# Depthwise convolution, gated experts and two batch norms on eight cores: GpSimd begins all halo transfers of a channel pair, ACT copies the rows below for both channels

### What is the reference?

```python
# x: (32, 256, 56, 56) float32; E = 4 experts, D = 64, COUT = 256, EPS = 1e-5
residual = x
y = conv_general_dilated(x, dw_w, (1, 1), padding=((1, 1), (1, 1)), feature_group_count=256)   # depthwise 3x3
y = relu(batchnorm(y, bn1_scale, bn1_bias))            # mean and variance over n, h, w
q = einsum('nchw,dc->ndhw', y, proj_w) + proj_b[None, :, None, None]
dist2 = sum(q * q, axis=1)[:, None] + sum(prototypes ** 2, axis=1)[None, :, None, None] \
        - 2.0 * einsum('ndhw,ed->nehw', q, prototypes)
weights = softmax(-abs(gamma) * dist2, axis=1)
expert_out = einsum('nchw,eoc->neohw', y, expert_w)
mixed = einsum('neohw,nehw->nohw', expert_out, weights)
out = relu(batchnorm(mixed, bn2_scale, bn2_bias) + residual)
```

### What does the change do?

All six halo transfers of a pair are now begun by GpSimd, behind its copy of the kept columns, on one semaphore. Before, GpSimd began the two corner transfers there, ACT the two short ends of the corners behind its copy of the rows below, and SyncE the last row and the last column right behind the patch load. ACT now copies the rows below of both channels in one instruction, and GpSimd copies none.

```diff
--- before.py
+++ after.py
@@ -273,9 +273,7 @@
         placed, placed_act, placed_dve = sem("placed"), sem("placed_kept_by_act"), sem("placed_kept_by_dve")
         patch_in = [sem(f"patch_loaded{i}") for i in range(X_SLOTS)]
         halo_in = [sem(f"halo_loaded{i}") for i in range(X_SLOTS)]
-        corner_in = [sem(f"corner_loaded{i}") for i in range(X_SLOTS)]
         cleared, cleared_pool, below_copied = sem("outside_cleared"), sem("outside_cleared_by_pool"), sem("below_copied")
-        below_copied_pool = sem("below_copied_by_pool")
         beside_copied = sem("beside_copied")
         conv_done, conv_kept, conv_measured = sem("conv_done"), sem("conv_kept"), sem("conv_measured")
         conv_out = [sem(f"conv_stored{i}") for i in range(STAGE_SLOTS)]
@@ -292,7 +290,7 @@
         out_stored = sem("out_stored")
 
         N_PARAMS = 10
-        HALO_LOADS, CORNER_LOADS = 16 * 4, 16 * 2
+        HALO_LOADS = 16 * 6
 
         def wait_cleared(engine, p):
 
@@ -301,23 +299,15 @@
             elif p < X_SLOTS:
                 engine.wait_ge(cleared_pool, p + 1 - X_SLOTS // 2)
 
-        def load_corner(queue, p):
-
-            s = p % X_SLOTS
+        def load_halo(queue, p):
+
+            s, across = p % X_SLOTS, len(TOP) // 2
             for h in range(2):
                 queue.dma_start(x_rows[CORNER_AT:QUAD:CORNER_STEP, s, h * GRID:(h + 1) * GRID - 1, 0:GRID_ROW - N],
                              x[p, CORNER_FROM:len(TOP), h].rearrange("o (y q) -> o y q", q=GRID_ROW)[:, 1:, N:]
-                             ).then_inc(corner_in[s], 16)
-
-        def load_corner_ends(queue, p):
-
-            s, across = p % X_SLOTS, len(TOP) // 2
+                             ).then_inc(halo_in[s], 16)
             queue.dma_start(x_ring[CORNER_LAST_ROW, s, :, DOWN:COLS - N], x_last_row[p, across - 2:across, :, N:]).then_inc(halo_in[s], 16)
             queue.dma_start(x_rows[CORNER_LAST_COL, s, :, GRID_ROW - N:], x_last_col[p, SIDE:]).then_inc(halo_in[s], 16)
-
-        def load_last(queue, p):
-
-            s = p % X_SLOTS
             queue.dma_start(x_ring[LAST_ROW, s, :, DOWN:], x_last_row[p]).then_inc(halo_in[s], 16)
             queue.dma_start(x_rows[BESIDE_LAST_COL, s, :, GRID_ROW - N:], x_last_col[p, 0:SIDE]).then_inc(halo_in[s], 16)
 
@@ -335,10 +325,6 @@
             sp.dma_start(place, taps_place).then_inc(place_in, 16)
             for p in range(1, X_SLOTS):
                 load_patch(p)
-            for p in range(X_SLOTS):
-                wait_cleared(sp, p)
-                load_corner_ends(sp, p)
-                load_last(sp, p)
             with nc.allow_non_contiguous_dma(reason="small parameters, once"):
                 sp.dma_start(proj_rows[:, :], proj).then_inc(params_in, 16)
                 sp.dma_start(proto_d[:, :], protoT).then_inc(params_in, 16)
@@ -357,7 +343,6 @@
                 if p + X_SLOTS < PAIRS:
                     sp.wait_ge(conv_done, p + 1)
                     load_patch(p + X_SLOTS)
-                    load_last(sp, p + X_SLOTS)
                 sp.wait_ge(conv_kept, p + 1)
                 sp.dma_start(conv[p], stage[:, p % STAGE_SLOTS, 0:SENT]).then_inc(conv_out[p % STAGE_SLOTS], 16)
             for stored in conv_out:
@@ -438,10 +423,8 @@
                 if p % BLOCK_PAIRS == 0:
                     pe.wait_ge(placed_act, PARTS // 2 + parts_by(p - 1))
                 pe.wait_ge(below_copied, p + 1)
-                pe.wait_ge(below_copied_pool, p + 1)
                 pe.wait_ge(beside_copied, p + 1)
                 pe.wait_ge(halo_in[s], HALO_LOADS * (p // X_SLOTS + 1))
-                pe.wait_ge(corner_in[s], CORNER_LOADS * (p // X_SLOTS + 1))
                 for j in range(COLS // SUB):
                     for h in range(2):
                         done = nc.tensor.matmul(psum[p % 2][h * POS:(h + 1) * POS, j * BANK:j * BANK + SUB],
@@ -519,30 +502,14 @@
                                     pattern=[[-1, P]], channel_multiplier=1).then_inc(ident_ready, 1)
 
 
-            def copy_below(p):
-                if p >= AHEAD + 1:
-                    pool.wait_ge(kept_copied, p - AHEAD)
-                wait_cleared(pool, p)
-                pool.wait_ge(patch_in[p % X_SLOTS], 16 * (p // X_SLOTS + 1))
-                nc.gpsimd.tensor_copy(x_ring[BELOW_AT:BELOW_AT + len(TOP), p % X_SLOTS, 1, 0:DOWN],
-                                      x_ring[BASE_AT:BASE_AT + len(TOP), p % X_SLOTS, 1, GRID_ROW:]).then_inc(below_copied_pool, 1)
-
-
             for p in range(X_SLOTS):
                 wait_cleared(pool, p)
-                load_corner(pool, p)
-            pool.wait_ge(ident_ready, 1)
-            for p in range(AHEAD):
-                copy_below(p)
-                pool.wait_ge(below_copied_pool, p + 1)
+                load_halo(pool, p)
             for p in range(PAIRS):
-                if p + AHEAD < PAIRS:
-                    copy_below(p + AHEAD)
-                    pool.wait_ge(below_copied_pool, p + AHEAD + 1)
                 pool.wait_ge(conv_kept, p + 1)
                 nc.gpsimd.tensor_copy(kept_columns(p)[:, 0], stage[:, p % STAGE_SLOTS, SENT:COLS]).then_inc(kept_copied, 1)
                 if p + X_SLOTS < PAIRS:
-                    load_corner(pool, p + X_SLOTS)
+                    load_halo(pool, p + X_SLOTS)
 
 
             pool.wait_ge(norm_ready, 2)
@@ -558,8 +525,8 @@
             def copy_below(p):
                 wait_cleared(act, p)
                 act.wait_ge(patch_in[p % X_SLOTS], 16 * (p // X_SLOTS + 1))
-                nc.scalar.activation(x_ring[BELOW_AT:BELOW_AT + len(TOP), p % X_SLOTS, 0, 0:DOWN],
-                                     x_ring[BASE_AT:BASE_AT + len(TOP), p % X_SLOTS, 0, GRID_ROW:], ACT.Copy
+                nc.scalar.activation(x_ring[BELOW_AT:BELOW_AT + len(TOP), p % X_SLOTS, :, 0:DOWN],
+                                     x_ring[BASE_AT:BASE_AT + len(TOP), p % X_SLOTS, :, GRID_ROW:], ACT.Copy
                                      ).then_inc(below_copied, 1)
 
             for p in range(AHEAD):
@@ -583,8 +550,6 @@
                                      ACT.Copy).then_inc(conv_kept, 1)
                 if p + AHEAD < PAIRS:
                     copy_below(p + AHEAD)
-                if p + X_SLOTS < PAIRS:
-                    load_corner_ends(act, p + X_SLOTS)
 
 
             nc.scalar.activation(root_of_one[:, :], ones[:, 0:1], ACT.Sqrt)
```

### Where does the old version spend its time?

The page is one execution under the profiler, slowest core; times in us unless marked ns, Lnnn a source line. Parts: engine busy times, 40 slices in busy tenths (PEclk is TensorE's granted clock), DMA queues, the critical chain, the costliest instruction groups (busy, mean ns, idle before and its releaser), DMA issues.

```text
span 1375.0 us, 18037 instructions; the slowest of 8 cores (1342.5 to 1375.0 us)
## 1 busy us (share of the span) xinstructions
PE 1038.6 (76%) x6344; PEld 742.3 (54%) x6344; DVE 1114.3 (81%) x1961; ACT 709.5 (52%) x744; POOL 587.4 (43%) x532
## 2 busy tenths in 40 slices
PE   4666666676677666666699999889999899979056
PEld 1222222232233232232399999789999789979033
DVE  7777777777777677777588888988888988898997
ACT  3555655556555555655455555445555355544015
POOL 7778777887778787878200000000000000000477
PEclk9889999989988999898799999999999999999578
DMA  6999999999999999999598888546665455543528
GB/s 182 318 317 317 304 319 315 316 313 316 311 299 301 313 320 315 312 312 304 191 269 257 254 246 254 189 151 206 207 207 190 151 197 183 184 154 122 210 82 338
DMA packets 110360, 345.43 MB, mean 251 GB/s; under 512 B 35712, under 2 KB 55360, under 8 KB 102080
## 3 DMA queue, kind: packets, MB, share of 16 engines
q1 hardware_dynamic: 97616, 338.66, 75.1%
q0 software_dynamic: 8192, 4.81, 1.7%
q10 hardware_dynamic: 4464, 0.83, 0.3%
HBM read 228.56 MB, written 115.61 MB: 250 GB/s over the span
## 4 chain that ended last, share of the span: by engine, by line
DVE 39%; DMA 31%; PE 11%; POOL 7%; ACT 4%; issue 4%; POOLq 2%; SPq 1%; ACTq 0%; DVEq 0%
DMA taps_x_kept_then_mixture<-in_x 30%; DVE taps_x_kept_then_mixture L782 13%; PE psum L447 9%; DVE taps_x_kept_then_mixture L776 9%; DVE q_norm L767 4%; POOL taps_x_kept_then_mixture L527 4%; ACT exps L614 2%; DVE stats L753 2%; POOLq L154 2%; DVE exp_total_inverse L774 1%; DVE distances L769 1%; DVE distance_beyond_nearest L771 1%; DVE gates L775 1%; DVE nearest L770 1%; DVE exp_total L773 1%
## 5 line engine op out<-in xcount | busy, mean ns | idle before, releaser
L447 PE MATMUL psum<-taps_x_kept_then_mixture 128*64 128x392 f32 x2048 | 428.9, 567 | 214.9 <-POOL taps_x_kept_then_mixture L527 121.5
L479 PE MATMUL psum<-xperts_projection_linear,n_conv_then_y_then_x_own 128*128 128x196 f32 x3136 | 552.9, 335 | 45.3 <-ACT n_conv_then_y_then_x_own L600 45.2
L479 PEld LDWEIGHTS psum<-xperts_projection_linear,n_conv_then_y_then_x_own 128*128 128x128 f32 x3136 | 524.5, 192 | 73.5 <-ACT n_conv_then_y_then_x_own L600 67.0
L447 PEld LDWEIGHTS psum<-taps_x_kept_then_mixture 128*64 128x64 f32 x2048 | 182.3, 153 | 421.4 <-issue 331.8
L527 POOL COPY taps_x_kept_then_mixture<-taps_x_kept_then_mixture 16x1344 f32<-16x1344 f32 x128 | 323.9, 2531 | 120.6 <-DMA taps_x_kept_then_mixture<-in_x 119.9
L667 DVE COPY taps_x_kept_then_mixture<-taps_x_kept_then_mixture 32x2688 f32<-32x2688 f32 x128 | 203.3, 1589 | 149.1 <-DMA taps_x_kept_then_mixture<-in_x 148.9
L552 POOL TENSOR_TENSOR ept_and_stats_then_x_own<-ept_and_stats_then_x_own,affine 128x1568 f32<-128x1568 f32 x4 | 38.3, 9598 | 634.3 <-DVE affine L730 621.7
L561 ACT ACTIVATE taps_x_kept_then_mixture<-taps_x_kept_then_mixture 16x1344 f32<-16x1344 f32 x128 | 169.2, 1322 | 210.0 <-DMA taps_x_kept_then_mixture<-in_x 209.7
L705 DVE BATCH_NORM_STATS2 ept_and_stats_then_x_own<-n_conv_then_y_then_x_own 128x6 f32<-128x392 f32 x512 | 252.4, 556 | 13.4 <-ACT n_conv_then_y_then_x_own L581 9.4
L600 ACT ACTIVATE n_conv_then_y_then_x_own<-n_conv_then_y_then_x_own,affine 128x1024 f32<-128x1024 f32 (+1 forms) x198 | 232.1, 1220 | 8.4 <-DMA n_conv_then_y_then_x_own<-conv_scratch 8.2
L581 ACT ACTIVATE n_conv_then_y_then_x_own<-psum 128x1568 f32<-128x1568 f32 x128 | 188.7, 1475 | 51.5 <-PE psum L447 46.0
(11 more groups left out here) (108 smaller groups left out, 429.6 us busy)
## 6 DMA issues: line engine op xcount, KB each, us to landing
taps_x_kept_then_mixture<-in_x SPq DMA_DIRECT2D x128, 784.0 KB, 13.9
conv_scratch<-n_conv_then_y_then_x_own SPq DMA_DIRECT2D x128, 688.0 KB, 13.7
n_conv_then_y_then_x_own<-conv_scratch SPq DMA_DIRECT2D x85, 1024.0 KB, 6.4
out<-taps_x_kept_then_mixture SPq DMA_DIRECT2D x16, 784.0 KB, 4.0
n_conv_then_y_then_x_own<-conv_of_last_columns SPq DMA_DIRECT2D x12, 1024.0 KB, 5.3
conv_of_last_columns<-taps_x_kept_then_mixture SPq DMA_DIRECT2D x11, 768.0 KB, 10.0
ept_and_stats_then_x_own<-in_x_own SPq DMA_DIRECT2D x7, 784.0 KB, 7.2
taps_x_kept_then_mixture<-in_x POOLq DMA_DIRECT2D x256, 18.0 KB, 6.5
```

The source lines that it names most:

```text
L447: done = nc.tensor.matmul(psum[p % 2][h * POS:(h + 1) * POS, j * BANK:j * BANK + SUB], taps_at[:, block % 2, 2 * (p % BLOCK_PAIRS) + h, :] ...
L479: done = nc.tensor.matmul(unit_psum(u)[:, t, 0:COLUMNS], y[:, u % CV_SLOTS, g, t * P:(t + 1) * P], weights[:, g, :], start=g == 0, stop=g ...
```

### What were the times without the change?

| | |
|---|---|
| median time of 3 runs | 1364.58 us (1363.62 to 1372.8) |
| the profiled execution's own time | 1376.81 us |
| its span, slowest core (4) | 1375.0 us; all cores 1342.5 to 1375.0 us |
| busy over the span | PE 76%, DVE 81%, ACT 52%, POOL 43% |
| granted TensorE clock, core 4 | 0.922 |
| DMA over the span | 345.43 MB, mean 251 GB/s |
| convolution stage, 43 to 640 us | DMA share 0.96, 312 GB/s |

### What happened to the run time?

About level: a run takes 0.33% less time than it did.

The kernel after takes 1363.57 us (median of 21 runs) where the kernel before takes 1369.57 us in the same sessions. The ratio is 0.9967, with a 95% interval of 0.9951 to 0.9982: 0.33% faster, 4.5 us of 1364.58 us, and within the 1% of the likeliest case. In 2 of the 21 runs after and 1 of the 21 before the cores of one die show a lower granted clock and the time is 3 to 4% longer; the medians include these runs and the ratio does not.

The account below looks back on a forecast made before the run. The DMA engines, busy 0.96, were taken to bound the convolution stage; of at most 13 us from a shorter landing-to-matmul path about 3 us would be kept, with nothing binding anew: 1362 us, between 1342 and 1395.

Parts of the forecast that it names:

- the likeliest case: Whole kernel: time within 1% of the kernel before, chance 0.48; faster by over 1% 0.24, slower by over 1% 0.28.
- the shorter path: Convolution stage, patch landing to matmul: about 0.4 us less once per lap of four pairs, about 3 us kept.
- the whole 13 us: Convolution stage: upper limit of the landing-to-matmul saving, about 0.4 us in each of at most 32 laps.
- The room that the forecast saw on GpSimd: Convolution stage: GpSimd's work of about 3.9 us against a pair's 5.1 us, about 1 us of room.
- the term for the issues: GpSimd in the convolution stage: six transfers begun instead of two, at 587 ns each, 3.5 us per pair.
- the forecast's counter-case: GpSimd's column transfers over 1.5 us, or VectorE hold-up: 0.5 us over per pair adds 64 us, 1428 us; slower 0.28.
- the 5.1 us at which the forecast had it cost: Convolution stage: time per pair, 540 us by 106 pairs; GpSimd's share costs time only once it passes this.

### Why the forecast number held and a step behind it did not

**The main cause.** The convolution stage, about 650 of 1364 us, was held by the DMA engines in the kernel before, and is held mainly by GpSimd in the kernel after, at nearly the same height: 4.97 us a pair before, 4.92 us after. With half of the patch loads left out the kernel before fell to 1251.11 us, while the kernel after, with the same bytes left out, stayed at 1358.78 us (before, with all bytes, on that chip: 1360.53 us); its GpSimd was busy 595.78 of 597 us at a DMA share of 0.75. From the other side, doing GpSimd's copy of the kept columns twice, 0.41 us more per pair, took the kernel after to 1.0236 of before. And with the last row and the last column given back to SyncE, two of the six issues, GpSimd had room (430.10 of 597 us) and the time stayed at 0.9955: the DMA engines, at a share of 0.98 to 0.99, stand there. That is why so large a change of the work's place moved the time by 0.33%.

**What the forecast had right.** It took the DMA engines as the bound (share 0.96 at 312 GB/s), and so no more than a small part of the shorter path to be kept. Moving the copies alone, with all transfers where they were, made the path from a patch's landing to its matmuls 0.40 us shorter (3.08 to 2.68 us), as forecast, and measured 0.9982 (0.9954 to 1.0011), where the whole 13 us would have been 0.990: that path is not what the stage waits for. ACT's doubled copy was put at 2.23 us and took 2.44 us, and it cost nothing that can be seen. The number, 1362 us or 0.2% less, lies close to the measured 0.33%, but in part by luck. The room that the forecast saw on GpSimd, 1 us a pair, was not there, and GpSimd's 4.92 us came out just below the 4.97 us at which the kernel before ran; the 0.41 us more of the copy done twice cost 2.7%.

**The step that failed.** "Nothing should bind anew, with about 1 us of room on both engines." So the forecast said of GpSimd, whose share it put at 3.9 us per pair. It is 4.9 us, and GpSimd now paces the stage: the term for the issues, 3.5 us, measured 4.5 us. The issues are not longer because of their many short runs, as the forecast's counter-case feared: the column transfer with the most runs takes 0.62 us alone, near a corner's 0.59 us. They are longer because one of them in most pairs meets VectorE's copy of the columns beside and lasts 1.5 to 2.0 us, so the six sum to 4.5 us. In the kernel before this hold-up was there too, but it lay in GpSimd's own copy of the rows below, which took 2.6 us against 1.3 us at its shortest, since both copies wait for the same landing. The timeline of the kernel before, core 4, shows the four instructions of one landing:

```profile
300.08 1.55 DVE L667 COPY taps_x_kept_then_mixture<-taps_x_kept_then_mixture 32x2688 f32<-32x2688 f32 x1 [1.45 <-DMA taps_x_kept_then_mixture<-in_x]
300.08 0.62 ACTq L315 DMA_DIRECT2D taps_x_kept_then_mixture<-in_x_last_row  x1
300.18 2.61 POOL L527 COPY taps_x_kept_then_mixture<-taps_x_kept_then_mixture 16x1344 f32<-16x1344 f32 x1 [1.18 <-DMA taps_x_kept_then_mixture<-in_x]
...
300.74 0.62 ACTq L316 DMA_DIRECT2D taps_x_kept_then_mixture<-in_x_last_col  x1
```

Taking the copy off GpSimd therefore did not free 2.6 us: about 1.1 us came back in what was left, 4.49 us of issues against 3.50 us unhindered and 0.49 us of kept columns against 0.35. With the copies alone moved, the two corner issues rose from 587 to 909 ns each. The counter-case had this half: "held up by VectorE" was the right cause, but the sum stayed below the 5.1 us at which the forecast had it cost.

The Trainium skill, in "DMA: Bandwidth & Descriptors", section "SWDGE vs HWDGE vs iDMA", says that GpSimd writes the descriptor rings into SBUF and that VectorE locks it out of that state during its 2-port modes, while transfers from the hardware path are immune. The trace here agrees: 0.62 us alone, 1.64 to 1.92 us under a VectorE copy of 1.55 us. ScalarE's issues agree too: in the kernel before its two issues of a pair ran under the same VectorE copy and took 0.62 us each (median over the run). No run here shows it for SyncE.

**The 4.5 us.** The forecast had about 3 us of them as what is kept of a shorter path; the run with the copies alone, which has this shorter path, does not show it (mean span of the cores 1361.3 us, against 1360.9 us for the kernel before in the same session). What the traces show is that the cores end the stage closer together when GpSimd paces them: 638.8 to 671.6 us before, 646.9 to 655.2 us after. Over the runs of the kernel after, the slowest core is 5.9 us above the mean of the eight; over 20 runs of the kernel before, in another session, it is 10.1 us above it. The slowest core is the metric. But with two transfers back on SyncE the cores spread again (17.6 us in place of 11.9 us between the fastest and the slowest, mean of the runs) and the time was no worse, 0.9955; there the mean span of the cores was 1355.8 us against 1360.9 us for the kernel before in the same session. So evenness is a part of it at most. One step does show a gain of this size by itself: the kernel with only the copies moved and the kernel after with two transfers back on SyncE differ only in the engine that begins the two short corner ends, and the mean span fell from 1361.3 us with ACT to 1355.8 us with GpSimd. The number of DMA packets did not fall with it (50111 and 52835 from 100 to 640 us on one core each), and why it helps stays open. With the corner ends alone given back to ACT the kernel after was 1.0094 of before, so there the same step is worth more, with a late transfer as its cause (below); how the 4.5 us divide is therefore not settled.

### What carries over to other kernels?

Before moving work onto an engine, add up its time per iteration from durations under the contention it will meet, not from the median of the undisturbed ones, and ask where a hold-up goes when the instruction that has absorbed it is taken away. When a stage has two bounds at the same height, relieving one shows nothing; load it or take the other away. A quarter of the bytes left out told in one run each whether the DMA engines held the stage alone: 1251.11 us for the kernel before, 1358.78 us for the kernel after.

### What did the runs show of the hardware?

- An issue of a small transfer on GpSimd takes 0.55 to 0.62 us, for 24 runs of 768 bytes as for 112 runs of 128 bytes; under a VectorE copy of 1.55 us it takes up to 1.99 us. An issue on ACT under the same copy took 0.62 us (median).
- With the corner ends begun by ACT and the rest by GpSimd, a transfer of 3.5 KB held TensorE until 16.28 us after its issue, with the DMA engines at a share of 0.96, while the same transfer begun by GpSimd landed after 7.1 us (median) at a share of 1.00. Why the one is so late is open.
- Eight cores that load at the same time under a DMA bound do not share evenly: in the kernel before they moved 312 to 325 GB/s, and the last pair came at 638.8 us on one core and at 671.6 us on another.
